# Two graph layers on eight cores: no ones column in the low half of the values, negated maxima made from PSUM, softmax weights scaled by ScalarE

### Which function is being tuned?

```python
h = relu(layernorm(x))                                   # x: 16 x 512 x 256, fp32
q, k, v = h @ Wq.T + bq, h @ Wk.T + bk, h @ Wv.T + bv
w = adj * exp(q @ k.T)                                   # 512 x 512 for each graph
x = x + (w / w.sum(2, keepdims=True)) @ v
h = relu(layernorm(x))
q2, k2 = split(h @ Wqk)
agg = adj @ (k2 * mask)
w2 = mask * (q2 * agg).sum(-1) / 16                      # one logit for each row
x = x + softmax(w2)[:, :, None] * (h @ Wv1)              # softmax over the 512 rows
```

### What does the change do?

The low half of the values loses its two extra columns: it has 256 columns, one memset fewer is made, and the 32 matmuls that take it as their moving operand write 256 columns in place of 258. The negated maxima are made from the transposed logits in PSUM (max with the scalar maximum, times -1) and no longer from the tile of ones in SBUF; the operands are of the same 4x128 shape. The scaling of the 128x4 exponentials moves from VectorE to ScalarE, for both graphs; VectorE keeps the reciprocal. ScalarE does it behind `exp_w` for the first graph, and behind the last `softmax_v` of the first graph for the second.

```diff
-        vh, vl = sb("vh", [P, T, VC], F32R), sb("vl", [P, T, VC], F32R)
+        vh, vl = sb("vh", [P, T, VC], F32R), sb("vl", [P, T, D], F32R)
...
+            def softmax(n):
+                act.wait_ge(winv_ready, n.count(1, 1))
+                nc.scalar.activation(soft[n.number][:], w_exp[:], ACT.Copy, scale=w_inv[:]).then_inc(soft_ready, 1)
...
             exp_w(first)
+            softmax(first)
             for t in range(T - 1):
                 softmax_v(first, t)
             exp_w(second)
             softmax_v(first, T - 1)
+            softmax(second)
...
-                nc.vector.tensor_tensor(vl[:, tiles, 0:D], ps[:, banks, 0:D], f32(vh[:, tiles, 0:D]), ALU.subtract
+                nc.vector.tensor_tensor(vl[:, tiles], ps[:, banks, 0:D], f32(vh[:, tiles, 0:D]), ALU.subtract
...
-                nc.vector.tensor_scalar(neg_max4[:], ones[0:T, :], max4[:], -1.0, ALU.mult, ALU.mult
+                nc.vector.tensor_scalar(neg_max4[:], small(n, 0, P)[0:T], max4[:], -1.0, ALU.max, ALU.mult
                                         ).then_inc(negmax4_ready, 1)
...
-            def softmax(n):
+            def inverse_sum(n):
                 dve.wait_ge(sum_psum, n.count(1, 1))
                 nc.vector.reciprocal(w_inv[:], small(n, SUM_COL, 1)).then_inc(winv_ready, 1)
-                dve.wait_ge(winv_ready, n.count(1, 1))
-                nc.vector.tensor_scalar(soft[n.number][:], w_exp[:], w_inv[:], None, ALU.mult).then_inc(soft_ready, 1)
-
-
-            nc.vector.memset(vl[:, :, D:VC].bitcast(F32), 0.0)
...
-                    accumulate(bank, [(Ph[:, j, rows_t], vh[:, j]), (Ph[:, j, rows_t], vl[:, j])],
-                               begins=j == 0, ends=False)
+                    accumulate(bank, [(Ph[:, j, rows_t], vh[:, j])], begins=j == 0, ends=False)
+                    accumulate(bank[:, 0:D], [(Ph[:, j, rows_t], vl[:, j])], begins=False, ends=False)
```

More of the change, by code:

```diff
@@ L595, in _ @@
             s2T_low(second, 1)
-            softmax(first)
+            inverse_sum(first)
             for t in range(T):
@@ L600, in _ @@
             maximum(second)
-            softmax(second)
+            inverse_sum(second)
             dve.wait_ge(soft_ready, second.count(1, 1))
```

### Where does the old version spend its time?

How to read it: one execution, slowest core, us unless ns; L and a number is a source line. 1 busy time by engine, 2 the same in 40 slices (tenths; PEclk the granted TensorE clock), 3 DMA queues, 4 the chain that set the end, 5 groups by cost and what they waited for, 6 DMA issues and landing times.

```text
span 79.6 us, 1208 instructions; the slowest of 8 cores (77.3 to 79.6 us)
## 1 busy us (share of the span) xinstructions
PE 73.5 (92%) x438; PEld 64.9 (82%) x438; DVE 54.8 (69%) x151; ACT 31.5 (40%) x59; POOL 23.2 (29%) x26
## 2 busy tenths in 40 slices
PE   5997379999999999999999999999999999999950
PEld 5996359898888889999988888999889868888940
DVE  0000947997979972998986998967988733776570
ACT  1500037286999735400396978000054051204300
POOL 4000050004499000000549999600420000215500
DMA  0889998699999978300000000000000000000545
GB/s 1 198 178 208 295 225 132 126 314 347 228 291 354 270 150 307 146 0 8 0 0 0 0 4 0 0 0 0 0 0 8 0 0 0 0 0 0 198 141 189
DMA packets 6101, 8.59 MB, mean 108 GB/s; under 512 B 336, under 2 KB 3536, under 8 KB 6096
## 3 DMA queue, kind: packets, MB, share of 16 engines
q1 hardware_dynamic: 5680, 8.00, 35.8%
q10 hardware_dynamic: 416, 0.52, 2.5%
HBM read 7.48 MB, written 1.05 MB: 107 GB/s over the span
## 4 chain that ended last, share of the span: by engine, by line
PE 71%; issue 9%; DMA 9%; DVE 4%; POOL 3%; ACT 1%; POOLq 0%
PE ps L616 67%; DMA x_in<-x 9%; PE ps L623 3%; POOL rstd L210 3%; DVE st L377 2%; DVE sTl L423 1%; ACT s2Th L295 1%; DVE x L606 1%; PE ps L756 0%; PE ps L752 0%; PE ps L748 0%; DVE ve L390 0%; DVE mom L382 0%; DVE nmr L401 0%; DVE mom L387 0%
## 5 line engine op out<-in xcount | busy, mean ns | idle before, releaser
L210 POOL TENSOR_TENSOR rstd<-ve,neg_half 128x4 f32<-128x4 f32 x4 | 4.6, 1138 | 33.9 <-DVE ve L390 33.9
L222 POOL TENSOR_TENSOR adj_in<-adj_in,mask_all 128x512 f32<-128x512 f32 x8 | 10.1, 1294 | 1.0 <-DVE xn L407 1.0
L616 PE MATMUL ps<-vh,Ph 128*128 128x258 f32 x32 | 8.1, 285 | 0.0
L616 PE MATMUL ps<-vl,Ph 128*128 128x258 f32 x32 | 8.0, 284 | 0.0
L377 DVE BATCH_NORM_STATS2 st<-x_in 128x6 f32<-128x256 f32 x8 | 2.8, 414 | 6.8 <-DMA x_in<-x 6.8
L761 PE MATMUL ps<-ones 128*128 128x128 f32 x32 | 6.5, 397 | 1.0 <-POOL ones L229 1.0
L761 PEld LDWEIGHTS ps<-ones 128*128 128x128 f32 x32 | 6.3, 308 | 1.0 <-POOL ones L229 1.0
L227 POOL TENSOR_TENSOR x<-sv,x 128x256 f32<-128x256 f32 x4 | 2.9, 735 | 14.2 <-ACT sv L305 14.2
L443 DVE TENSOR_TENSOR ps<-ps,adjT_in 128x512 f32<-128x512 f32 x8 | 5.6, 698 | 1.6 <-ACT ps L283 1.6
L616 PE MATMUL ps<-hTh,sTh 128*128 128x512 f32 x16 | 6.6, 411 | 0.1
L257 ACT ACTIVATE xn<-x_in,nmr,rstd 128x256 f32<-128x256 f32 x5 | 2.9, 600 | 8.8 <-DVE nmr L401 8.8
(11 more groups left out here) (139 smaller groups left out, 198.2 us busy)
## 6 DMA issues: line engine op xcount, KB each, us to landing
adjT_in<-adjT SPq DMA_DIRECT2D x2, 1024.0 KB, 14.9
adj_in<-adj SPq DMA_DIRECT2D x2, 1024.0 KB, 16.2
x_in<-x SPq DMA_DIRECT2D x1, 512.0 KB, 11.6
wqkT_sb<-wqkT SPq DMA_DIRECT2D x1, 512.0 KB, 12.2
mask_all<-nodemask SPq DMA_DIRECT2D x2, 256.0 KB, 15.7
out<-x SPq DMA_DIRECT2D x2, 256.0 KB, 2.5
out<-x SPq DMA_DIRECT2D x4, 128.0 KB, 2.0
wq_sb<-wq_cols SPq DMA_DIRECT2D x1, 262.0 KB, 5.9
```

The lines of the kernel that those rows point to most:

```text
L210: nc.gpsimd.tensor_tensor(rstd[:], ve[:], neg_half[:], ALU.pow).then_inc(rstd_sem, 1)
L222: nc.gpsimd.tensor_tensor(adj_t, adj_t, mask_all[n.number][:], ALU.mult).then_inc(adjm_ready, 1)
L616: mm = nc.tensor.matmul(out_ap, stationary, moving, start=begins and i == 0, stop=ends and i == len(pairs) - 1)
```

### How fast was the old version?

| what | before |
|---|---|
| times of three runs, us | 80.53, 82.31, 143.54 (median 82.31) |
| profiled execution: time, span of the slowest core, us | 81.4, 79.6 |
| TensorE busy, share of the span | 73.5 us, 92% |
| VectorE busy, share | 54.8 us, 69% |
| ScalarE busy, share | 31.5 us, 40% |
| GpSimd busy, share | 23.2 us, 29% |
| TensorE matmuls in the chain that ended last (helper line 616) | 67% of the span |

### Did it help?

Change in run time: -0.58%.

| | before | after |
|---|---|---|
| median of 22 runs, us | 81.53 | 80.70 |
| lowest, highest, us | 80.51, 143.54 | 80.12, 82.04 |
| TensorE busy in the profiled execution, us | 73.5 | 74.1 |
| VectorE busy, us | 54.8 | 53.9 |
| ScalarE busy, us | 31.5 | 32.1 |

Some executions of either kernel are longer, most of them with a lower granted clock on a core or more; the ratio of after to before over the undisturbed ones is 0.9942 with a 95% interval of 0.9917 to 0.9968, and the profiled execution of after is one of the longer ones. So the kernel became faster by 0.6%, or 0.47 us of 81 us (0.26 to 0.67).

The account below looks back on a forecast made before the run. The prediction took TensorE to bound the kernel; 0.2 us from its hole plus 0.1 from narrower matmuls gave 0.3 us. It forecast 81.6 us, near the profiled 81.4 and the median of 82.31 less the sum, range 80.1 to 82.6.

Parts of the forecast that it names:

- TensorE bounds the kernel, and only its work and its holes count: Whole kernel: TensorE is busy for 92% of the span, so a saving counts only by shortening its work or filling a hole.
- The hole in TensorE's list before the second graph's negated maxima is worth 0.2 us: TensorE idles 0.22 us awaiting VectorE's second-graph maxima; having them 0.37 us earlier fills nearly all of it, 0.2 us.
- From PSUM the negated maxima take about 0.3 us beside GpSimd: VectorE's second-graph negated maxima, read from PSUM while GpSimd adds: about 0.3 us in place of 0.67 from SBUF.
- The two columns taken from 32 matmuls are worth 0.13 us at most: TensorE's 32 low-half matmuls: 284 ns each against 280 for 256 columns, so 0.13 us at most, by columns alone less.
- The removed memset is worth nothing: At the kernel's start: the memset ran while x was still on its way, so removing it gains nothing.
- Scaling on ScalarE takes 0.25 to 0.3 us and starts the additions 0.2 us earlier, and keeps VectorE from becoming the limit: Second-graph weight scaling, 0.52 us on VectorE: about 0.25 to 0.3 on ScalarE, additions some 0.2 us earlier, only keeping VectorE off the limit.
- The level: Whole kernel's time: 81.6 us, set near the profiled run's 81.4 and the median of 82.31 less the 0.3 us sum.

### Why was the prediction right, and which of its terms were off?

The prediction was 81.6 us, a gain of 0.3 us, within 2% of before. Measured: 80.70 us, a ratio of 0.9942 (0.9917 to 0.9968), or 0.47 us (0.26 to 0.67) gained. The main cause that the runs show is that TensorE, which sets the end, has less to do where the 32 narrower matmuls stand: the two stretches of its list that hold them, of 120 and 96 matmuls, got shorter by 0.09 us (from 18.80) and 0.08 us (from 16.90), and with the narrow low half alone they came out at 18.72 and 16.82 us, as with the whole change (18.71 and 16.82). The second part is one hole in TensorE's list, 0.08 us. These make 0.25 us, at the low edge of the measured interval; the rest of the 0.47 us is not accounted for.

- **TensorE bounds the kernel, and only its work and its holes count.** Right. The last addition of VectorE starts 0.31 us after the start of TensorE's last matmul both before and after, and the one part of the change that did not shorten TensorE's list, the move of the scaling, left that so.
- **The hole in TensorE's list before the second graph's negated maxima is worth 0.2 us.** Mis-sized: 0.08 us. The 0.22 us that the forecast took for the hole is the time from the end of one weight load to the start of the next, that of the maxima's transpose. Even with the maxima ready in time these two loads have a gap: after the change they start at 73.56 and 73.88 us, the first takes 0.19, so 0.13 us remain. The hole was 0.08 to 0.09 us of the 0.22. With the negated maxima from PSUM alone the piece fell from 0.22 to 0.15 us, and having them 0.3 us earlier gave no more.
- **From PSUM the negated maxima take about 0.3 us beside GpSimd.** Right: 0.34 us, and the same 0.34 with GpSimd still, where the SBUF form took 0.28 alone and 0.65 to 0.67 beside GpSimd. So the change of source costs 0.06 us where GpSimd is idle, off the path, and saves 0.33 where it works. The SBUF form ended 0.08 us after GpSimd's addition ended, on all eight cores, though it started 0.15 us after the addition did: by these rows it was held up until then, so its price depends on how much of GpSimd's instruction is still to come. The Trainium skill, "SBUF — State Buffer", section "Who interferes with whom", says that a VectorE instruction in a two-port mode contends with GpSimd for the shared pair of ports, and one with at most one SBUF input outside those modes doesn't. The measured pair fits it: all inputs of the SBUF form came from there, the PSUM form was as fast beside GpSimd as alone (0.34 us). That the SBUF form ran in such a mode is not shown.
- **The two columns taken from 32 matmuls are worth 0.13 us at most.** Mis-sized, too small: 0.17 us, or 0.15 to 0.16 in the mean of the cores. The bound came from the means of 284 and 280 ns, which are durations of overlapping matmuls, rounded, and from different stages; the mean of the same matmuls fell by only 2 ns, while the stretches give 5 ns for each, of which 3 ns lie in the step behind the narrowed matmul itself. A saving in the rate of issue is read from the length of a stretch of known count.
- **The removed memset is worth nothing.** It ended 0.9 us after the start, and the first tile of x landed at 7.8 us, so nothing waited for it; this is read from the times and was not tested alone.
- **Scaling on ScalarE takes 0.25 to 0.3 us and starts the additions 0.2 us earlier, and keeps VectorE from becoming the limit.** The sizes are right: 0.30 us, and about 0.2 us earlier against TensorE's last matmul (1.30 or 1.38 us ahead of it, by core, where it was 1.09 or 1.15). The last half is wrong. With the scaling back on VectorE and the rest kept, the additions started as late as before the change and the last one still waited for TensorE, ending 0.80 us after its last matmul started, the same as after.
- **The level.** The forecast stood on three runs of before (median 82.31) and one profiled execution (81.4): 81.6 plus the gain of 0.3 is a level of 81.9 us, where before has 81.53 over 22 runs. So 0.37 us of the 0.9 between forecast and result are the level. The other 0.53 is how much further the medians lie apart than 0.3 us: 0.17 of it is the gain by the ratio, and the remaining 0.36 is not shown to be the kernel's. That 80.70 fell in the range rests on its width, 80.1 to 82.6, more than on the terms.

What stays open: the measured 0.47 us less the 0.25 found leaves 0.2 us, and by the interval 0.01 to 0.42. No stretch between the first transposes and the last addition holds it: as a whole that part got shorter by 0.27 us in the mean of the cores. Ahead of it (9.2 to 12.8 us) and behind it, where the results are stored (2.1 to 3.0 us), the cores of one execution differ by far more, so it can't be told from chance there. Also open is why a matmul of 258 columns is paid 5 ns over one of 256, when 16 columns more, from 272 to 288, cost 7.3; the width of a row and the place where it starts in SBUF changed together.

### What carries over to other kernels?

When TensorE works without a gap, count what a change takes out of its list, and take the price from how the length of a long run without waits changes, not from the mean duration of one matmul. The idle time printed before a wait is not what an earlier release gives back: look up the spacing that the same instruction has where nothing holds it. A small VectorE instruction that spreads one value can read another tile of the right shape, if the operation gives the value back from it: here a tile of ones by a product, or the logits themselves by a maximum, as none exceeds the maximum. Where GpSimd is busy beside it, one in PSUM was the cheaper source (0.34 against 0.67 us here); with GpSimd idle the one in SBUF was (0.28 against 0.34).

### What did the runs show of the hardware that was not expected?

- The width of an fp32r matmul was not paid evenly just past 256 columns. By the length of the stretch, shared out on the matmuls changed: from 256 to 258, 5 ns; from 258 to 264, 0.8 ns; from 264 to 272, 3.1 ns; from 272 to 288, 7.3 ns. The place of the rows in SBUF changed with the width.
- A stretch on TensorE that holds no wait repeats to 0.01 us over cores and executions (16.90 us, and 16.82 with the narrow half), and the one with waits to 0.05 us, while the times of whole runs spread over 2 us and more. A gain of 0.1% is seen at once in the trace and not at all in ten or twelve timed runs: the ratios of the parts, 0.9988, 0.9938 and 0.9984 (the last without the scaling on ScalarE), have intervals of 0.4 to 0.6% on either side and don't even stand in the order of what the parts changed.
- A VectorE instruction on 4x128 values from SBUF took 0.28 us alone and 0.65 to 0.67 us when it started 0.15 us into GpSimd's addition of 0.74 us; it then ended 0.08 us after that addition, on every core. GpSimd's two additions took 1.53 us beside it and 1.55 us beside the PSUM form, so it was VectorE alone that paid.
